# Attention with eight buffers of shifted scores, scores asked for ahead of the transposes, and a later copy of the transposes

### What does this kernel compute?

```python
attn = jnp.einsum('bhnd,bhmd->bhnm', qn, kn) * scale[None]   # qn, kn: normalized q, k
attn = jax.nn.softmax(attn + bias[None], axis=-1)
out = jnp.einsum('bhnm,bhmd->bhnd', attn, v).transpose(0, 2, 1, 3).reshape(b, N, c)
o0, o1 = out[..., :c // 2], out[..., c // 2:]
out = jnp.concatenate([_lin(o0, proj1_w, proj1_b), _lin(o1, proj2_w, proj2_b)], axis=-1)
x = x + out
```

### What was edited?

The shifted scores and their exponentials get eight buffers (RING) in place of four; the four new ones lie in xn_tok. VectorE waits for the transposes of eight units back instead of four before it writes one. TensorE asks for the scores of the pair two ahead at the start of a step, behind a wait for the reductions that free their PSUM banks, and no longer between the transposes and the products with the values. VectorE copies the transposes of a unit five steps behind its reductions instead of three. Six offsets of the steps that finish an image move later; O_COPY stays at 17.

```diff
--- before.py
+++ after.py
@@ -1745,13 +1745,15 @@
             parts = [v.rearrange("p (t w h a d) -> p t w h a d", t=TPG, w=2, h=HEADS1, a=4)
                      for v in (x16[:, 0:T // 2], w_stage[:, 2 * GTOK:4 * GTOK].bitcast(F16))]
             qk_b = x16[:, T // 2:].rearrange("p (q w s j n) -> p q w s j n", q=2, w=2, s=2, j=2)
-            prob = sq[:, :, :].rearrange("p t c -> p (t c)").rearrange("p (b a n) -> p b a n", b=4, a=2)
+            prob = [v.rearrange("p t c -> p (t c)").rearrange("p (b a n) -> p b a n", b=4, a=2)[:, b, :, :]
+                    for v in (sq[:, :, :], xn_tok[:, :, :]) for b in range(4)]
+            RING = len(prob)
             prob_t = w_stage[:, :].rearrange("p (b n) -> p b n", b=4)
             squares = sq[:, 0:16, :].rearrange("p t c -> p (t c)").rearrange("p (q t c) -> p q t c", q=2, t=TPG)
             lows = w_stage[:, 0:2 * GTOK].rearrange("p (q t c) -> p q t c", q=2, t=TPG)
             val_b = rt[:, 0:4, :, :].rearrange("p k t e -> p (k t e)").rearrange(
                 "p (q m h v) -> p q m h v", q=2, m=2, v=VPAD)
-            nmax = sbl("nmax", [P, 4, 2])
+            nmax = sbl("nmax", [P, RING, 2])
             inv_sum = sbl("inv_sum", [P, 2 * HEADS1])
             o_tok = sbl("o_tok", [P, 2, HEADS1, DH1])
             o_ch = w2[0:KC, 5 * GTOK:5 * GTOK + N]
@@ -1988,8 +1990,8 @@
 
 
 
-            O_HEADS, O_NORM, O_ADD = 12, 15, 19
-            O_VIEW, O_TURN, O_PROJ = 10, 12, 14
+            O_HEADS, O_NORM, O_ADD = 14, 17, 20
+            O_VIEW, O_TURN, O_PROJ = 12, 14, 16
             O_COPY = 17
 
             def stream(eng, step, start=0):
@@ -2036,6 +2038,9 @@
                     def step(i, k):
                         if k % 2:
                             return
+                        if (unit := units(k, i, 0)) is not None:
+                            pe.wait_ge(shifted, unit[0] + 2)
+                        scores(k, i)
                         if units(k, i, -LAG) is not None:
                             for copied in (pt_dve, pt_act):
                                 pe.wait_ge(copied, i * (STEP // 2) + ((k - LAG) // 2 + 1))
@@ -2045,9 +2050,8 @@
                                 for a in range(2):
                                     for m in range(2):
                                         last = nc.tensor.transpose(ps[:, 4 + u, (2 * a + m) * P:(2 * a + m + 1) * P],
-                                                                   prob[:, (k + u) % SB, a, m * P:(m + 1) * P], idn[:, :])
+                                                                   prob[(k + u) % RING][:, a, m * P:(m + 1) * P], idn[:, :])
                                 last.then_inc(pt_ps, 1)
-                        scores(k, i)
                         if (unit := units(k, i, -LAG)) is not None:
                             n = k - LAG
                             nt, hp, q = unit[1] // 4, unit[1] % 4, n // UPI % 2
@@ -2101,8 +2105,8 @@
                         if (unit := units(k, i, 0)) is not None:
                             act.wait_ge(shifted, unit[0] + 1)
                             for a in range(2):
-                                last = nc.scalar.activation(prob[:, k % SB, a, :], prob[:, k % SB, a, :], ACT.Exp,
-                                                            bias=nmax[:, k % SB, a:a + 1], scale=-1.0)
+                                last = nc.scalar.activation(prob[k % RING][:, a, :], prob[k % RING][:, a, :], ACT.Exp,
+                                                            bias=nmax[:, k % RING, a:a + 1], scale=-1.0)
                             last.then_inc(exped, 1)
                         if (unit := units(k, i, -2)) is not None and k % 2:
                             act.wait_ge(pt_ps, unit[0] + 1)
@@ -2120,19 +2124,19 @@
                     def step(i, k):
                         if (unit := units(k, i, 0)) is not None:
                             nt, hp = unit[1] // 4, unit[1] % 4
-                            if units(k, i, -SB) is not None:
-                                dve.wait_ge(pt_ps, unit[0] + (1 - SB))
+                            if units(k, i, -RING) is not None:
+                                dve.wait_ge(pt_ps, unit[0] + (1 - RING))
                             dve.wait_ge(s_ps, unit[0] + 1)
                             dve.sem_inc(scores_seen, 1)
                             for a in range(2):
                                 last = nc.vector.tensor_tensor_reduce(
-                                    out=prob[:, k % SB, a, :], in0=ps[:, k % SB, a * N:(a + 1) * N],
+                                    out=prob[k % RING][:, a, :], in0=ps[:, k % SB, a * N:(a + 1) * N],
                                     in1=rel_bias[:, nt, hp + 4 * a, :], scale=1.0, scalar=3e38,
-                                    op0=ALU.add, op1=ALU.min, accum_out=nmax[:, k % SB, a:a + 1])
+                                    op0=ALU.add, op1=ALU.min, accum_out=nmax[:, k % RING, a:a + 1])
                             last.then_inc(shifted, 1)
-                        if (unit := units(k, i, -3)) is not None and k % 2:
+                        if (unit := units(k, i, -5)) is not None and k % 2:
                             dve.wait_ge(pt_ps, unit[0] + 1)
-                            nc.vector.tensor_copy(prob_t[:, (k - 3) % 4, :], ps[:, 4, :]).then_inc(pt_dve, 1)
+                            nc.vector.tensor_copy(prob_t[:, (k - 5) % 4, :], ps[:, 4, :]).then_inc(pt_dve, 1)
                         if (b := image(k, i, O_HEADS)) is not None:
                             dve.wait_ge(o_ps, b + 1)
                             nc.vector.tensor_copy(o_heads[:, :], ps[:, 6 + (k - O_HEADS) // UPI % 2, :]
```

### What did one profiled run look like?

One profiled execution on the slowest core, in us unless ns is written; L12 is line 12 of the kernel. 1 busy time (PEld: TensorE's weight loads), 2 busy tenths in 40 slices (PEclk: granted clock), 3 DMA queues, 4 the chain that ended last, 5 costly groups with the idle time before them and its releaser, 6 DMA issues. The chain is left out here.

```text
span 1263.8 us, 21789 instructions
## 1 busy us (share of the span) xinstructions
PE 933.6 (74%) x6760; PEld 612.6 (48%) x6760; DVE 765.3 (61%) x1958; ACT 620.0 (49%) x1251; POOL 232.9 (18%) x220
## 2 busy tenths in 40 slices
PE   3778334788879793457888884898774999977387
PEld 1567221677778783455666663343452333324232
DVE  6688789233333333587888786777577444444764
ACT  3443210233333243457777783776434677754254
POOL 2000201656555542300000001011001000000100
PEclk9665555799998897656999897899695999988689
DMA  3212060011000012000111100000001000000000
GB/s 113 69 46 65 16 102 3 21 20 20 17 20 19 20 17 70 12 34 25 43 41 50 45 31 17 1 0 0 18 0 34 1 1 0 0 7 4 9 1 33
DMA packets 25262, 33.02 MB, mean 26 GB/s; under 512 B 11376, under 2 KB 14422, under 8 KB 24814
## 3 DMA queue, kind: packets, MB, share of 16 engines
q1 hardware_dynamic: 20206, 27.50, 7.6%
q0 software_dynamic: 4992, 4.67, 1.8%
HBM read 19.31 MB, written 4.91 MB: 19 GB/s over the span
## 5 line engine op out<-in xcount | busy, mean ns | idle before, releaser
L1617 DVE SCALAR_TENSOR_TENSOR routed_hid_stage<-ps,routed_act_stage 128x512 f32<-128x512 f32 (+1 forms) x117 | 70.4, 603 | 178.5 <-ACT routed_act_stage L1401 148.7
L1690 PE MATMUL ps<-routed_x_stage,w_sb 128*128 128x256 f16 x858 | 123.7, 285 | 40.5 <-ACT routed_x_stage L1409 33.4
L988 ACT ACTIVATE hid_stage<-ps,b_col_sb 128x512 f32<-128x512 f32 x192 | 122.9, 684 | 47.1 <-PE ps L929 46.9
L1401 ACT ACTIVATE routed_act_stage<-ps 128x512 f32<-128x512 f32 x117 | 70.3, 602 | 130.1 <-PE ps L1690 102.7
L1700 PE MATMUL ps<-w_sb,routed_hid_stage 128*128 x936 | 125.5, 278 | 4.3 <-issue 4.3
L2104 ACT ACTIVATE sq_sb<-sq_sb,nmax_stage 128x256 f32<-128x256 f32 x256 | 110.8, 499 | 34.6 <-DVE nmax_stage L2128 34.6
L1700 PEld LDWEIGHTS ps<-w_sb,routed_hid_stage 128*128 128x128 f32 x936 | 118.5, 198 | 7.3 <-issue 5.0
L1690 PEld LDWEIGHTS ps<-routed_x_stage,w_sb 128*128 x858 | 85.7, 104 | 59.4 <-issue 44.7
L929 PE MATMUL ps<-x_sb,w_sb 128*128 (+1 forms) x384 | 103.8, 388 | 6.1 <-ACT hid_stage L988 6.1
L946 PE MATMUL ps<-hid_stage,w_sb 128*64 128x512 f32 x384 | 105.4, 627 | 0.0
L311 POOL TENSOR_TENSOR st_sb<-st_sb,neg_half_sb 128x16 f32<-128x16 f32 x10 | 28.9, 2903 | 404.5 <-DVE st_sb L245 404.5
(11 more groups left out here) (368 smaller groups left out, 1714.3 us busy)
## 6 DMA issues: line engine op xcount, KB each, us to landing
w_stage_sb<-f_w SPq DMA_DIRECT2D x32, 176.0 KB, 3.1
x_sb<-w_sb SPq DMA_DIRECT2D x16, 256.0 KB, 2.3
rt_sb<-vals_stage SPq DMA_DIRECT2D x16, 256.0 KB, 2.3
rel_bias_sb<-bias_bands SPq DMA_DIRECT2D x16, 128.0 KB
w_stage_sb<-f_w SPq DMA_DIRECT2D x14, 128.0 KB, 3.0
w_sb<-f_w SPq DMA_DIRECT2D x1, 1536.0 KB
routed_got_stage<-expert_rows,take_stage POOLq DMA_INDIRECT x78
expert_out<-routed_rows_stage,give_stage POOLq DMA_INDIRECT x78
```

The costliest lines, as they stand in the source:

```text
L988: nc.scalar.activation(hid[:, n % RING, :], ps[:, n % H_BANKS, :], func, bias=b1_col[:, b:b + 1], scale=UNSCALE).then_inc(h_act, 1)
L1401: nc.scalar.activation(act_h[:, n, :], ps[:, H1 + (q + n) % 2, :], ACT.Silu, scale=UNSCALE).then_inc(h_act, 1)
L1617: last = nc.vector.scalar_tensor_tensor(hid[:, q % 2, n, 0:full], ps[:, H3 + (q + n) % 2, 0:full], UNSCALE, act_h[:, n, 0:full], ALU.mult, ...
L1690: last = nc.tensor.matmul(o, w16[:, part, bass.ds(col, P)], xb[:, q % 2, :], start=(part == 0), stop=(part == 1))
```

### What were the times without the change?

| | before |
|---|---|
| median of 3 runs, us | 1263.89 (1262.38 to 1264.11) |
| profiled execution, us | 1265.58 |
| its span, us | 1263.8 |
| TensorE matmul busy in the span | 933.6 us, 74% |
| VectorE busy | 765.3 us, 61% |
| ScalarE busy | 620.0 us, 49% |

### Did it help?

Slower: a run takes 1.5% more time than it did.

| | before | after |
|---|---|---|
| median, us | 1264.0 (1262.38 to 1267.09, 10 runs) | 1282.26 (1279.68 to 1288.5, 8 runs) |
| ratio to before | | 1.0153, 95% interval 1.0132 to 1.0175 |
| span of the profiled execution, us | 1263.8 | 1282.9 |
| first to last addition to x_tok (L2151 before, L2155 after), us | 605.6 to 769.4 | 603.1 to 783.9 |

What follows compares the result with a forecast made beforehand. No engine is full in attention's steady part; waits bound it. Per image, a 1.8 us chain for a 1.0 us wait, plus 0.4, less 0.3, nets about 0.9, 13.5 us in 15 images: 1277 us, range 1260 to 1288.

Steps and rivals of the forecast that it cites:

- The wait that goes: Attention's steady part: TensorE's wait ahead of the output projection for ScalarE's copy vanishes, 1.0 us per image, 16.0 in 16.
- The wait that comes: After each projection TensorE's transposes wait for VectorE's addition (0.28), two reductions (0.42 each) and copy (0.69): 1.8 us in all.
- The heads' copy: One step later VectorE's heads' copy (0.69 us) stands ahead of the next transposes' copy; some 0.4 us should show.
- The gains elsewhere: Gains outside the named waits, put at 0.3 us; most of VectorE's waits for buffers were to go.
- The net: Attention's steady part: about 0.9 us lost per image in 15 images, 13.5 us in all.
- The rival that stayed a rival: VectorE's chain after the projection is mostly hidden, 16.0 us come back, about 1248 us; chance of a faster kernel 0.22.

### Why was the prediction right?

The forecast was 1277 us, slower, with a range of 1260 to 1288. Measured were 1282.26 us, 18.3 us more than the 1264.0 before. The direction and the mechanism held; the size was short by 5 us, and the term that was missing is the clock.

The main cause: VectorE's addition of a finished image, at its step 20, must wait for TensorE's projection at the end of step 16, and the changed order put the copy that frees TensorE's next transposes behind that addition. TensorE then stood idle 1.55 to 1.64 us after each of the first twelve projections. With the addition moved one step later, behind the copy, and nothing else changed, the kernel took 1255.6 us instead of 1282.26, and the wait right after the projection was gone. With the addition left in its place and the copy taken back to three steps behind its reductions, it took 1252.33 us.

- **The wait that goes.** The forecast said that TensorE's wait of 1.0 us per image for ScalarE's copy of the turned output, 16.0 us in all, would vanish with the later projection. It fell to 0.5 us in all.
- **The wait that comes.** The forecast read a chain of 1.8 us after each projection from the order of VectorE's instructions: addition, two reductions, copy. From the start of the addition (654.25) to the end of the copy (655.98) it measured 1.73 us in one image. TensorE, which computes scores meanwhile, was idle for 1.63 us ahead of its next transposes, so taking the chain for the wait was good to 0.2 us. The copy did not pass the instructions ahead of it: VectorE sat idle 1.67 us ahead of the addition, though the transposes that the copy reads had ended at 652.91 (651.82 + 1.09), 1.3 us before the addition began. The Trainium skill, page "TensorE: Matmul & The Clock Gate", section "Architectural detail: the array is 16× 32×32, not 1× 128×128", states that VectorE's queue is strictly first in, first out. The trace agrees, with this idle time.
- **The heads' copy.** The forecast put 0.4 us on VectorE's copy of the heads, which one step later stands ahead of the next copy of transposes. TensorE waited 0.58 us there, but only in images at the full clock; where the clock had fallen the transposes before it took up to 1.97 us, and this wait did not show. Putting the heads' copy behind the copy of the transposes as well, on top of the later addition, took the kernel from 1255.6 to 1249.69 us.
- **The gains elsewhere.** The forecast put them at 0.3 us per image, with no row behind it, and said that most of VectorE's waits for buffers would go. The waits from 580 to 780 us before show no reduction of VectorE that waits for the transposes that free a buffer. What went was the wait of its copy for the transposes that it reads, 22.8 us before and 1.2 after, and 26.5 us of waiting for the projection came. In images at the full clock waits of 1.63 and 0.58 us came, and 1.19 us went (the mean of the waits ahead of the projection in the five such images before). That is 1.02 us net, and these images grew by 0.79, so some 0.2 us was gained, an estimate from one profile of each kernel.
- **The term that was missing: the clock.** The net was forecast at 0.9 us per image, 13.5 us in 15 images; it was 1.12 us, and 17.0 us from the first addition to the last, 15 images later. The forecast priced all work at the full clock. In the changed kernel's trace only three of eleven images kept it (from one addition to the next 12.16 us each); in the other eight the clock fell to 0.50 around the end of the new wait or in the step behind it, and they took 12.9 to 13.1 us. Before, there were four such falls in eleven images. The five images without one took 11.37 us in the mean (10.90, 11.71, 11.66, 11.64 and 10.93), and all eleven 11.64. So images at the full clock grew by 0.79 us (12.16 - 11.37), a little less than the 0.9 forecast, and the remaining 0.33 us per image (1.12 - 0.79), about 5 us in all, came with more time at the lower clock. The Trainium skill, page "TensorE: Matmul & The Clock Gate", section "What's actually happening", states that the array's clock has a half and a full rate, chosen by how busy TensorE has been. The trace agrees: the falls after the change follow the new wait, and the kernel with the addition moved, without that wait, was granted 1.00 from 600 to 740 us.
- **The rival that stayed a rival.** The forecast's way to the other side was a chain that is hidden, 1248 us. The chain closes once in every image, so by the order of the instructions more buffers would not hide it; no run varied their number. Where the copy stood ahead of the addition the kernel did come to 1250 to 1256 us. With the addition and the heads' copy both behind the copy of the transposes, the deeper buffers, the scores in front and the later offsets together are worth about 15 us (1264.47 before, 1249.69 so). A part of that is the clock, 1.00 from 600 to 740 us against 0.95 before; what each of the three brings was not measured apart.

What stays open: the profiled spans differ by 19.1 us, of which 14.5 lie ahead of the last addition (769.4 to 783.9 us); the other 4.6 lie in stages that the change does not touch. From the last addition to the end the six profiled kernels took between 493.6 and 499.1 us (494.4 before, 499.0 after), though their work there is the same; why it varies was not followed further. The split between wait and clock comes from one profile of each kernel, not from a run that holds the clock.

### What carries over to other kernels?

Before the steps of a software pipeline are shifted against each other, write down the order of each in-order engine around the rarest operation, and look for a long wait ahead of something that another engine needs soon. Here a deeper ring of buffers did not help while an instruction that waits for the end of a peer's step stood ahead of the copy that the peer's next step needs; moving that one instruction behind the copy took the kernel from 1282.26 to 1255.6 us. A new wait of TensorE is to be priced together with the clock that follows it: here some 5 of the 17 us lost came with the lower clock.

### What did the hardware show that was not expected?

Idle times of TensorE of only 1.55 to 1.64 us, once in 12 to 13 us, went with falls of the granted clock from 1.00 to 0.50 in eight of eleven images; in the other three the same wait brought no fall. Before, with waits of 0.8 to 1.5 us ahead of the projection, there were four falls in eleven images. The kernel with the addition moved, whose waits from 600 to 740 us were at most 0.99 us, kept 1.00 there. With the scores put back behind the transposes the mean clock was 0.68, and an image took 19.4 us ((840.3 - 626.9) / 11 between additions), where full-clock durations had led to about 15. The clock is not all of that: the three of these images whose mean clock was 0.81 still took 17.55 to 17.69 us.
